# First attention of a four-layer transformer block: masked scores zeroed by the vector engine, two copies moved to ScalarE, low-rank products in pairs

## What was changed

The first attention's mask becomes a multiplication by 0 or 1 (`kept`, made once from the `causal` constant): DVE multiplies the scores from PSUM into SBUF, and takes the maximum and the difference from there. The four mask matmuls of a step, the product with `later_k`, the exponential of the negative maximum and the two `mix` operations go. In the first two attentions ACT instead of DVE copies the projected values (after its query and key copies) and the turned output (between the two halves of its copy of the turned probabilities). The ternary product is added between the two halves of the scores instead of after them. The low-rank products are made two at a time, from two copies of the factors on rows 0 to 15 and 32 to 47, into banks 6 and 7, in steps 2 to 5 instead of 2 to 9, and copied out as 1,024 columns.

+
+                dve.wait_ge(S["const_ready"], 1)
+                dve.tensor_scalar(kept, kept, 0.0, None, ALU.is_equal).then_inc(S["group_ready"], 1)
+                dve.wait_ge(S["group_ready"], 3)

         def side_work_dve(dve, st, b):

...
+            if not 0 <= i < LORA_PAIRS:
                 return
             if i == 0:
                 weights_in(pe, 3)
             wait(pe, S["lora_kept"], i)
             pe.wait_ge(S["v_ready"], projected_by(k))
+            pe.wait_ge(S["oT_ready"], k)
             wait(pe, S["tern_added"], shown(k - 2))
-            if i < KT * F // SB:
-                k, c = divmod(i, F // SB)
-                last = pe.matmul(ps[:, 6, :], afc[:, k * P:(k + 1) * P], bfcT[:, c * SB:(c + 1) * SB],
-                                 start=True, stop=True)
-            else:
-                for j in range(SB // D):
-                    t = (i - KT * F // SB) * (SB // D) + j
-                    last = pe.matmul(ps[:, 6, j * D:(j + 1) * D], aproj[:, t * P:(t + 1) * P], bprojT,
-                                     start=True, stop=True)
-            last.then_inc(S["lora_done"], 1)
+            for n in range(SB // D):
+                for j in range(2):
+                    part = 2 * i + j
+                    if part < KT * F // SB:
+                        t, c = divmod(part, F // SB)
+                        if n == 0:
+                            pe.matmul(ps[:, 6 + j, :], afc[j][:, t * P:(t + 1) * P], bfcT[j][:, c * SB:(c + 1) * SB],
+                                      start=True, stop=True).then_inc(S["lora_done"], 1)
+                    else:
+                        t = (part - KT * F // SB) * (SB // D) + n
+                        last = pe.matmul(ps[:, 6 + j, n * D:(n + 1) * D], aproj[j][:, t * P:(t + 1) * P], bprojT[j],
+                                         start=True, stop=True)
+                        if n == SB // D - 1:
+                            last.then_inc(S["lora_done"], 1)

         def keep_lora(act, k):

             i = k - 2
-            if not 0 <= i < LORA_PARTS:
+            if not 0 <= i < LORA_PAIRS:
                 return
-            act.wait_ge(S["lora_done"], i + 1)
-            act.mul(lora_sum[:, i * SB:(i + 1) * SB], ps[:, 6, :], 2.0).then_inc(S["lora_kept"], 1)
-
-        VALUE_BIAS_AT = LORA_PARTS + 2
...

```diff
@@ -751,13 +765,15 @@
 
                     pe.wait_ge(S["x_added"], at(st, 0))
                 wait(pe, S["pT_ready"], 2 * M(b) - 1 + pair)
-                for g in (2 * pair, 2 * pair + 1):
-                    pe.matmul(ps[:, g, :], ident_b[:, :], bc(additive[:, :], 4, 1), start=True, stop=True)
+                if a > 0:
+                    for g in (2 * pair, 2 * pair + 1):
+                        pe.matmul(ps[:, g, :], ident_b[:, :], bc(additive[:, :], 4, 1), start=True, stop=True)
                 for j in range(4):
                     for g in (2 * pair, 2 * pair + 1):
                         rows = slice(32 * g, 32 * g + 32)
                         last = pe.matmul(ps[:, g, j * P:(j + 1) * P], qm[rows, s, j % 2, j // 2, :],
-                                         kT[rows, s, j // 2 % KEY_TILES[a], :], start=False, stop=True, skip_group_check=True)
+                                         kT[rows, s, j // 2 % KEY_TILES[a], :], start=(a == 0 and j == 0), stop=True,
+                                         skip_group_check=True)
                 last.then_inc(S["s_done"], 1)
 
             def turn_probs(b, half):
@@ -773,16 +789,11 @@
                 pe.wait_ge(S["pT_ready"], 2 * M(b) + 2)
                 pe.wait_ge(S["v_ready"], N(b) + 1)
                 wait(pe, S["oT_ready"], N(b))
+                if a == 0:
+                    wait(pe, S["lora_kept"], shown(b - 1, LORA_PAIRS))
                 for h in range(H):
                     last = pe.matmul(ps[VW * (h % 4):VW * (h % 4 + 1), 7, h // 4 * P:(h // 4 + 1) * P],
                                      v1[:, s, h, :], probsT[:, place(h) * P:(place(h) + 1) * P], start=True, stop=True)
-                if a == 0:
-
-                    wait(pe, S["x_added"], b)
-                    if b != NB - 2:
-                        pe.wait_ge(S["xT_ready"], b + 3 - (b == NB - 1))
-                    last = pe.matmul(ps[:, 4, 0:H * (HD + 1)], later_k[:, :], v1[:, s, :, 0:HD + 1],
-                                     start=True, stop=True)
                 last.then_inc(S["o_done"], 1)
 
             def turn_heads(b):
...
+            def copy_values(copy, b, o):
+                act.wait_ge(S["v_done"], N(b) + 2)
+                wait(act, S["o_done"], N(b))
+                copy(v1[:, o, :, 0:HD], bc(ps[:, 6, 0:HD], H, 1) if a == 1
+                     else ps[:, 6, 0:D].rearrange("p (h d) -> p h d", d=HD)).then_inc(S["v_ready"], 1)
+
+            def copy_out(copy, b, o):
+                act.wait_ge(S["oT_done"], N(b))
+                wait(act, S["y_done"], N(b) - 2)
+                copy(oT[:, o, :, :], ps[:, 7, 0:D].rearrange("p (k n) -> p k n", k=KT)).then_inc(S["oT_ready"], 1)
 
             def exponentiate(b, half):
                 act.wait_ge(S["less_ready"], 2 * M(b) + half + 1)
@@ -882,11 +904,6 @@
                 if exists(b):
                     exponentiate(b, 0)
                     exponentiate(b, 1)
-                    if a == 0:
-                        wait(act, S["on_ready"], b - 1)
-                        act.activation(e0[:, s, :].rearrange("q (t g p) -> q g t p", t=2, g=4),
-                                       nm[:, s, :].rearrange("q (g t p) -> q g t p", t=2, g=4), ACT.Exp, scale=-SCALE)\
-                           .then_inc(S["e0_ready"], 1)
                 if exists(b + 1):
                     act.wait_ge(S["qk_done"], N(b) + 2)
                     wait(act, S["s_done"], 2 * M(b))
@@ -908,12 +925,16 @@
                                        bias=bias_k[3][:, 1:2]).then_inc(S["k_ready"], 1)
                     elif a == 1:
                         act.copy(kT[:, o, 0, :], ps[:, 5, D:D + P]).then_inc(S["k_ready"], 1)
-                if exists(b):
-                    wait(act, S["o_done"], N(b))
-                    for half in range(2):
+                    if a < 2:
+                        copy_values(act.copy, b, o)
+                for half in range(2):
+                    if exists(b):
+                        wait(act, S["o_done"], N(b))
                         act.wait_ge(S["t_done"], 2 * M(b) + half + 1)
                         act.copy(probsT[:, half * 8 * P:(half + 1) * 8 * P],
                                  ps[:, 2 * half:2 * half + 2, :].rearrange("p g n -> p (g n)")).then_inc(S["pT_ready"], 1)
+                    if a < 2 and half == 0 and exists(b - 1):
+                        copy_out(act.copy, b, o)
                 if a == 0 or a == 1 and b >= 0:
                     k = b if a == 0 else b + NB + 1
                     tern_copy(act, k)
@@ -932,36 +953,39 @@
 
             def step(b, s):
                 o = 1 - s
+                beside = a == 0 or a == 1 and b >= 0
+                k = b if a == 0 else b + NB + 1
                 if a == 0 and b == 1:
                     dve.wait_ge(S["tanh_ready"], 1)
                 if exists(b):
 
-                    if a == 0:
-                        wait(dve, S["e0_ready"], b - 1)
                     wait(dve, S["t_done"], 2 * M(b))
                     for half in range(2):
                         n = 2 * M(b) + half + 1
+                        cols = exps[:, half * 8 * P:(half + 1) * 8 * P].rearrange("p (i n) -> p i n", n=P)
                         scores = ps[:, 2 * half:2 * half + 2, :].rearrange("p g (j n) -> p (g j) n", n=P)
                         most = nm[:, s, 8 * half:8 * half + 8]
                         dve.wait_ge(S["s_done"], n)
+                        if a == 0:
+
+                            dve.tensor_tensor(cols, scores, bc(kept, 8, 1), ALU.mult).then_inc(S["masked"], 1)
+                            dve.wait_ge(S["masked"], n)
+                            scores = cols
                         dve.tensor_reduce(most, scores, AX.X, ALU.max).then_inc(S["max_done"], 1)
                         dve.wait_ge(S["max_done"], n)
-                        if a == 0:
-                            dve.tensor_scalar(most, most, floor[:, :], None, ALU.max).then_inc(S["nm_ready"], 1)
-                            dve.wait_ge(S["nm_ready"], 2 * b + half + 1)
-                        dve.tensor_tensor(exps[:, half * 8 * P:(half + 1) * 8 * P].rearrange("p (i n) -> p i n", n=P),
-                                          scores, bc(most, P, 2), ALU.subtract).then_inc(S["less_ready"], 1)
-                beside = a == 0 or a == 1 and b >= 0
-                k = b if a == 0 else b + NB + 1
-                if beside:
+                        dve.tensor_tensor(cols, scores, bc(most, P, 2), ALU.subtract).then_inc(S["less_ready"], 1)
+                        if beside and half == 0:
+                            tern_add(dve, k)
+                if beside and not exists(b):
                     tern_add(dve, k)
                 if exists(b - 1):
                     normalise(b - 1, o)
                 if exists(b + 1):
-                    dve.wait_ge(S["v_done"], N(b) + 2)
-                    wait(dve, S["o_done"], N(b))
-                    dve.tensor_copy(v1[:, o, :, 0:HD], bc(ps[:, 6, 0:HD], H, 1) if a == 1
-                                    else ps[:, 6, 0:D].rearrange("p (h d) -> p h d", d=HD)).then_inc(S["v_ready"], 1)
+                    if a == 3:
+                        dve.wait_ge(S["v_done"], N(b) + 2)
+                        wait(dve, S["o_done"], N(b))
+                        dve.tensor_copy(v1[:, o, :, 0:HD], ps[:, 6, 0:D].rearrange("p (h d) -> p h d", d=HD))\
+                           .then_inc(S["v_ready"], 1)
                     if a == 0:
                         dve.wait_ge(S["q_ready"], M(b) + 2)
                         dve.wait_ge(scale_loaded[0 if b + 1 < 2 else 1], 16)
@@ -969,10 +993,11 @@
                         dve.tensor_tensor(kT[:, o, :, :], ps[:, 5, D:2 * D].rearrange("p (t n) -> p t n", t=KT),
                                           bc(key_scale[:, b + 1, :], KT, 1), ALU.mult).then_inc(S["k_ready"], 1)
                 if exists(b - 1):
-                    dve.wait_ge(S["oT_done"], N(b))
-                    wait(dve, S["y_done"], N(b) - 2)
-                    dve.tensor_copy(oT[:, o, :, :], ps[:, 7, 0:D].rearrange("p (k n) -> p k n", k=KT))\
-                       .then_inc(S["oT_ready"], 1)
+                    if a == 3:
+                        dve.wait_ge(S["oT_done"], N(b))
+                        wait(dve, S["y_done"], N(b) - 2)
+                        dve.tensor_copy(oT[:, o, :, :], ps[:, 7, 0:D].rearrange("p (k n) -> p k n", k=KT))\
+                           .then_inc(S["oT_ready"], 1)
                     dve.wait_ge(S["y_done"], N(b))
                     wait_bias(dve, st, b - 1)
...
                 dve.wait_ge(S["h_turned"], N(b) + 1)
                 heads = ps[:, 7, :].rearrange("p (h d) -> p h d", d=VW)[:, :, 0:HD + 1]
-                if a == 0:
-                    dve.wait_ge(S["e0_ready"], b + 1)
-                    dve.tensor_tensor(mix[:, :, :], ps[:, 4, 0:H * (HD + 1)].rearrange("p (h d) -> p h d", d=HD + 1),
```

(70 more changed lines are left out.)

5 lines of the change are left out of this document (2 added, 3 removed).

## What the kernel has to compute

```python
# first attention: context is the key and value; 16 heads of 16
dots = einsum('bhqd,bhkd->bhqk', q, k) / sqrt(HD)
dots = dots * x2_mask[:, None, None, :]
dots = dots * tril(ones((s1, s2)))          # zero, not -inf
y = einsum('bhqk,bhkd->bhqd', softmax(dots), v)  ->  y @ Wo.T + bo
# first ffn
x_int = clip(round(x / scale), -127, 127)
out = (x_int * scale) @ (ternary_weight - 1).T + bias
# second attention: one key head and one value head for 16 query heads
scores = where(triu(ones, k=1), -inf, q @ k.T * scale);  softmax(scores) @ v @ w_o
# second ffn: weights rounded to 8 bits, plus a rank-16 product
h = gelu(x @ Wq_fc.T + b_fc + 2 * (x @ A_fc.T) @ B_fc.T);  the same with proj
# every part: x = x + tanh(g) * part(layernorm(x))
```

## Baseline

| what | value |
|---|---|
| time, median of 3 runs | 781.18 us (777.62 to 781.34) |
| the profiled execution | 778.65 us, span of its slowest core 776.8 us |
| busy share of the span | PE 82%, DVE 52%, ACT 36%, POOL 30% |
| 66 to 80 us (a step of the first attention) | PE 13.19, DVE 12.26, ACT 6.80, POOL 7.53 us busy of 14; granted clock 1.00 |
| 108 to 122 us (its end) | PE 8.53, DVE 9.27 us busy of 14; granted clock 0.91 |
| 122 to 136 and 136 to 150 us (change of stage) | PE 11.05 and 13.54 us busy of 14; granted clock 0.62 and 0.50 |
| PE, 30 to 130 us, L755 (mask) | 24 matmuls, 7.2 us; L784 (`later_k`) 16, 6.1 us; L609 and L614 (low-rank) 16, 7.7 us |
| ACT, the same stretch | copies of 256 columns 0.37 us each; two query copies 0.82 us; copies of 1,024 columns 1.01 us |

### Its profile

The page is one execution under the profiler, slowest core; times in us unless marked ns, Lnnn a source line. Parts: engine busy times, 40 slices in busy tenths (PEclk is TensorE's granted clock), DMA queues, the critical chain, the costliest instruction groups (busy, mean ns, idle before and its releaser), DMA issues.

```text
span 776.8 us, 16148 instructions; the slowest of 8 cores (772.6 to 776.8 us)
## 1 busy us (share of the span) xinstructions
PE 640.2 (82%) x6506; PEld 458.9 (59%) x6506; DVE 407.1 (52%) x949; ACT 276.4 (36%) x517; POOL 235.0 (30%) x339
## 2 busy tenths in 40 slices
PE   6999986998986999899999766899975995666554
PEld 5777764786863658777877544687754542222223
DVE  2788872577865112676767387467664141111112
ACT  1536351344552222455544212365552221111110
POOL 2174635404934112344434023001111532111121
PEclk9999996599986999999999889899997696655778
DMA  8960000000030000000000087000003999999991
GB/s 213 328 225 3 1 2 0 1 2 1 2 109 1 0 1 0 2 2 3 2 3 2 3 273 269 1 2 1 2 1 119 273 326 351 349 348 343 343 329 62
DMA packets 12040, 83.48 MB, mean 107 GB/s; under 512 B 3376, under 2 KB 4784, under 8 KB 7344
## 3 DMA queue, kind: packets, MB, share of 16 engines
q1 hardware_dynamic: 8096, 80.48, 31.1%
q0 software_dynamic: 2560, 1.06, 0.6%
q10 hardware_dynamic: 1312, 0.92, 0.5%
HBM read 79.82 MB, written 1.05 MB: 104 GB/s over the span
## 4 chain that ended last, share of the span: by engine, by line
PE 53%; DMA 17%; issue 11%; DVE 9%; ACT 6%; POOL 3%; SPq 0%; DVEq 0%; POOLq 0%; ACTq 0%
DMA weights_early<-in_experts 10%; DMA expert_slot<-in_experts 6%; PE ps L759 5%; PE ps L711 4%; PE ps L1089 4%; PE ps L1650 4%; PE ps L1661 4%; PE ps L767 3%; PE ps L777 2%; PE ps L755 2%; PE ps L1117 2%; PE ps L804 2%; PE ps L1035 2%; ACT wide L1210 2%; PE ps L1863 2%
## 5 line engine op out<-in xcount | busy, mean ns | idle before, releaser
L301 POOL TENSOR_TENSOR veps<-mv,const 128x1 f32<-128x1 f32 x56 | 12.6, 224 | 236.4 <-DVE mv L296 228.8
L947 DVE TENSOR_REDUCE nm<-ps 128x8 f32<-128x1024 f32 x48 | 58.5, 1219 | 29.8 <-PE ps L759 29.5
L1964 DVE COPY o_part<-ps 128x256 f32<-128x256 f32 x32 | 13.6, 425 | 115.5 <-PE ps L1882 108.1
L1831 POOL DMA_DIRECT2D o_all<-o_part x64 | 32.1, 506 | 121.1 <-DVE o_part L1964 121.1
L759 PEld LDWEIGHTS ps<-kT,qm 32*128 32x128 f32 x768 | 49.4, 196 | 21.7 <-issue 21.7
L952 DVE TENSOR_TENSOR probs<-ps,nm 128x1024 f32<-128x1024 f32 x48 | 58.8, 1224 | 1.7
L759 PE MATMUL ps<-kT,qm 32*128 32x128 f32 x768 | 58.9, 294 | 0.0
L767 PE MATMUL ps<-const,probs 128*128 128x128 f32 x384 | 53.1, 284 | 3.5 <-ACT probs L865 3.4
L865 ACT ACTIVATE probs<-probs 128x1024 f32<-128x1024 f32 x48 | 49.6, 1056 | 12.1 <-DVE probs L952 11.9
L915 ACT COPY probs<-ps 128x1024 f32<-128x1024 f32 x48 | 47.6, 1031 | 6.7 <-PE ps L767 6.5
L767 PEld LDWEIGHTS ps<-const,probs 128*128 128x128 f32 x384 | 45.7, 147 | 7.3 <-ACT probs L865 5.9
(11 more groups left out here) (264 smaller groups left out, 1437.1 us busy)
## 6 DMA issues: line engine op xcount, KB each, us to landing
weights_early<-in_experts SPq DMA_DIRECT2D x12, 2048.0 KB, 28.0
expert_slot<-in_experts SPq DMA_DIRECT2D x8, 2048.0 KB, 41.8
wide<-in_experts SPq DMA_DIRECT2D x3, 2048.0 KB, 33.4
weights_mid<-in_experts SPq DMA_DIRECT2D x3, 2048.0 KB, 36.2
after_slot<-in_experts SPq DMA_DIRECT2D x3, 2048.0 KB, 40.0
groups_slot<-in_experts SPq DMA_DIRECT2D x3, 2048.0 KB, 43.4
weights_early<-in_weights SPq DMA_DIRECT2D x1, 2377.5 KB, 27.7
weights_early<-in_weights SPq DMA_DIRECT2D x1, 2180.0 KB, 18.6
```

The lines of the kernel that those rows point to most:

```text
L947: dve.tensor_reduce(most, scores, AX.X, ALU.max).then_inc(S["max_done"], 1)
L1831: eng.dma_start(o_all[CT * t + e:CT * t + e + 1, :, :], o_part[CT * t:CT * t + NB, i:i + 1, :])\
```

## Timing with the edit

Run time went up by 3.0%.

The changed kernel takes 804.32 us (median of 4 runs, 802.72 to 805.5) against 781.18 us (median of 3): a ratio of 1.0298, 95% interval 1.0263 to 1.0332. It is slower by 23 us. Executions in the chip's slower state, in which a die shows a lower granted clock and the time is some per cent longer, are left out of all times and ratios here (one of the kernel before, at 825.23 us). The profiled execution took 803.21 us, the span of its slowest core is 801.3 us.

A forecast was written before the change was run, and what follows sets the result against it. The loop between residual additions through DVE and ACT was to replace the tensor engine as the bound. First attention +5 and about +6, second about +9, stage change about -8: about +11 us; predicted 791 us, between 772 and 808.

The forecast's parts named there:

- the loop takes over from PE: First attention: PE's step shortens about 2.7 us, but residual addition to residual addition through DVE and ACT takes 14.0 us, against 13.1.
- the pause of 0.81 us before the value projection: First attention: PE's longest pause, put down to DVE's ternary addition after both halves; expected to go with the change.
- The six steps: First attention, residual additions: 14.0 us each against 13.1 gives +5 us; weight maxima and small side work on top, about +6.
- the weight maxima of 2.25 us: First attention: two weight maxima of 2.25 us, hidden until now, come on top of the loop's time.
- The first sample: Start of the first attention, up to the first residual addition: the prediction's sum has no term for it.
- The second attention: Output copy behind queries, keys, values and first half's copy: exponential to next addition 3.1 to 4.6 us; six steps lose about 9.
- The change of stage: Between attentions, at half clock: four low-rank steps fewer, later-keys product and two mix additions give back about 8 us, perhaps more.
- the way in which the prediction said it could end faster: GpSimd finishes its tokens, PE doesn't pause near 118 us, clock stays up: 769 us; faster by over 0.5% had chance 0.27.
- The sum: Whole kernel: the prediction's terms for both attentions and the stage change added to about +11 us, predicted time 791 us.
- DVE's passes: First attention, per half: three passes over 1,024 columns at about 1.22 us each, where there were two and a small one.

## Afterwards

### Why the prediction was right in kind and wrong in size

**Main cause.** The loss of 23 us comes mostly from the output copy's place in ACT's order. ACT does it after the second exponential, the query copies (and key copy), the values and half of the probabilities, and the output projection, on which the next residual addition hangs, waits for it: 1.07 us in the second attention, where the time from the exponential to the next addition went from 3.1 to 4.6 us. With this one call moved ahead of the queries, still on ACT, the changed kernel took 790.7 us instead of 804.3. With that copy alone back on DVE it took 789.9 us, with both copies back 786.9 us. In the second attention this is the queue and not the clock: the stage took 81.4 us before the change at a granted clock of 0.91, 92.7 us at 0.88 after it, and 81.4 us at 0.91 with both copies back. The second cause is the third pass of DVE over 1,024 columns: with the mask put back on PE alone the kernel took 795.6 us. With both undone, and only the pairs and the new place of the ternary addition left, it took 776.1 to 787.0 us and the ratio to the kernel before was 0.994 (0.984 to 1.004). Part of what the two cost is the half clock that follows the pauses they give PE, about 7 us in six steps of the first attention (97.7 us, and 90.6 us with the pauses filled by spare matmuls).

**That the loop takes over from PE: right.** The prediction said that PE's step gets shorter by about 2.7 us, and that the loop through DVE and ACT would set the pace instead. In the changed kernel PE pauses 2.43 us in a step for the division on DVE and 1.01 us for ACT's output copy, and is busy 83.1 of 98.4 us in the six steps, much of it at half clock, where it was busy 74.0 of 78.8. One thing of the shorter step was misread: the pause of 0.81 us before the value projection, which the prediction put down to the ternary addition, ends in the row with `issue` and not with DVE, and a pause of 0.77 us stands at the same place after the change (87.85 us, slowest core).

**The six steps: +11 us forecast, +18.9 us measured.** The loop was added up as 14.0 us with everything at full clock, plus the weight maxima of 2.25 us that were hidden before, which stand in the open now. With PE's pauses filled by spare matmuls the granted clock stayed at 0.98 to 1.00 on all cores, and the six steps took 90.6 us, 11.8 us over the kernel before, which is the forecast. Its two parts fit less well, so that the sum is partly luck: the four steps without a maximum took 14.5 us in the mean instead of 14.0, and a step with a maximum took 1.7 us more than that mean, where the forecast put 2.25 us on top (before the change it was 1.1 us already, so the maximum was not quite hidden). Without the filling the six steps took 97.7 us at a clock of 0.79 on the slowest core. The step that failed is this one: the sum took the clock of the kernel before, 1.00, for a PE that now pauses in every step. It was mis-sized by about 7 us. The Trainium skill, "TensorE: Matmul & The Clock Gate", Part 1, says that "the default state is throttled, and activity releases the throttle". The trace agrees as far as that the clock fell behind pauses, of 2.43 and 1.01 us, and came back while PE was busy: 0.50 from 60 to 74 us with PE busy 14.00 of 14 us, 1.00 from 76 us on.

**The first sample: nothing forecast, +5.2 us measured.** This term is missing from the sum without a reason. The first residual addition came at 43.5 us instead of 38.3. There is no other sample to hide the longer pass behind, and a pause of 2.55 us on the slowest core was followed by a clock of 0.50 from 28 to 40 us. With the pauses filled the addition came at 40.9 us, so half of the loss is the clock and half the loop.

**The second attention: +9 us forecast, +11.3 measured.** The mechanism was named ahead, the output copy behind queries, keys, values and half the probabilities, and its size of 1.5 us, from the second exponential to the addition, fits the trace (3.1 to 4.6 us). That the stage as a whole fits is partly luck. The forecast counted six steps where the stretch has seven; the two shortest steps lost only 1.3 and 1.0 us; and in one step 5.2 us were lost, most of it without a term in the sum: a normalisation on DVE lasted 4.58 us beside an operation of GpSimd of 4.51 us, where it takes 0.40 us otherwise and took 1.90 us in that step before the change. All eight cores show it, and so they do in the two other kernels with the output copy late on ACT (mask put back alone, pauses filled); with the copy moved ahead or back on DVE none was longer than 1.90 us. So the late copy shifts DVE's step against GpSimd's side work; that the two hold each other up is read from the rows and was not tried by itself. With both copies back on DVE the stage took 81.4 us, as before the change; with the mask put back and the copies left on ACT it took 91.6.

**The change of stage: 8 us forecast to come back, 12.4 measured.** Between the attentions the changed kernel took 34.7 us instead of 47.1. The forecast had counted the work taken out, at half clock. The clock there was 0.90 on the slowest core where it had been 0.68. At a like clock, 0.71 to 0.74, cores took 46.1 to 47.6 us before the change and 39.9 to 41.8 us in the changed kernel with the output copy moved ahead; by that comparison about 6 us are the work taken out and the other 6 the clock. So part of the way in which the prediction said it could end faster, a clock that stays up through the change of stage, did come true, and it was not nearly enough. What brought the clock up there was not tried by itself; with the pauses filled it varied from core to core, 33.0 us at 1.00 and 41.7 us at 0.75.

**The sum.** Forecast +10 us in the time of 791 us ("about +11" in the sum), measured +23 us: 5.2 + 18.9 - 12.4 + 11.3 = 23.0 us. Against the forecast's terms the first sample is 5.2 us over, the six steps 7.9, the second attention 2.3, and the change of stage gave back 4.4 more: 11 us in all. The other 2 us are the forecast's own adding up, whose terms (11 + 9 - 8) come to 12 and not to 10 or 11.

**DVE's passes were sized right.** The mask pass, which reads PSUM, took 1,218 ns for 1,024 columns, the maximum 1,220 ns, and nine of twelve subtractions from SBUF 1.22 to 1.23 us (the mean of all twelve is 1,286 ns). The Trainium skill, "VectorE: DVE Perf Modes", in its section on the extra latency of operations that read SBUF, gives (N+151)/0.96 ns for an fp32 addition of two tensors, checked there at 512 and 2,048 columns; by that an estimate for 1,024 columns is 1,224 ns, and the rows of the mask and of those nine subtractions agree.

### What to carry to other kernels

When an operation moves to another engine, don't compare busy times (the copy took 0.40 us on ACT and 0.42 us on DVE): look up what stands ahead of it in the new engine's order at the moment when its result is waited for, and add that to the loop. Here the same copy on the same engine was worth 13.7 us by its place. And when a change takes the pace away from the tensor engine, price its matmuls at the clock that a pausing engine is granted, and look for side work (here two passes of 2.25 us) that was mostly hidden behind it. A longer step also moves what runs beside it: here a DVE operation of 0.40 us came to stand beside a GpSimd operation and lasted 4.58 us.

### What the runs showed of the hardware that was not expected

Pauses of PE of 2.43 and 2.55 us were followed by stretches of 12 us and more at 1.2 GHz, during which PE was busy nearly without a break. Spare matmuls that nobody reads kept 2.4 GHz and shortened six steps by 7 us, with little gain in the end (801.9 us instead of 804.3), as some cores lost the clock later. Besides the two levels some cores showed a steady 0.81 (four with the mask put back on PE, two with the output copy moved, six with it back on DVE), up to about 172 us; its cause is not shown. Two low-rank products on rows 0 to 15 and 32 to 47 took 1.13 us together at full clock, where one took 1.12 us before: they ran side by side. Core 0, after the change and before it:

```profile
57.31 1.13 PE L622 MATMUL ps<-wide 16*128 16x512 f32 x4
...
49.73 1.12 PE L609 MATMUL ps<-wide 16*128 16x512 f32 x2
```
